# A first-layer bias moved from a fold into the weights to the relus, in a routed graph network and mixture of experts

**Profiler page.** One profiled execution on the slowest core, in us unless ns is written; L12 is line 12 of the kernel. 1 busy time (PEld: TensorE's weight loads), 2 busy tenths in 40 slices (PEclk: granted clock), 3 DMA queues, 4 the chain that ended last, 5 costly groups with the idle time before them and its releaser, 6 DMA issues.

```text
span 818.6 us, 25604 instructions
## 1 busy us (share of the span) xinstructions
PE 765.7 (94%) x6705; PEld 742.1 (91%) x6721; DVE 539.1 (66%) x3035; ACT 390.9 (48%) x1011; POOL 292.7 (36%) x385
## 2 busy tenths in 40 slices
PE   4999899899349999999999999999999999999996
PEld 2679899899249999999999999999999999999996
DVE  4479899899616666666666666666666666666664
ACT  4479899797123343434343333434343434343341
POOL 4027777677712222222222222222222222222222
PEclk9999999999559999999999999999999999999999
DMA  7235545444361341213553131316346653164100
GB/s 238 60 79 156 156 127 153 133 146 168 117 188 37 96 132 55 80 49 95 147 150 93 37 94 34 94 38 204 103 122 189 180 153 103 48 208 135 43 18 1
DMA packets 68172, 91.34 MB, mean 112 GB/s; under 512 B 12654, under 2 KB 36602, under 8 KB 68129
## 3 DMA queue, kind: packets, MB, share of 16 engines
q1 hardware_dynamic: 56482, 72.30, 31.1%
q0 software_dynamic: 9056, 17.33, 5.9%
q10 hardware_dynamic: 2592, 1.25, 0.5%
HBM read 212.73 MB, written 23.19 MB: 288 GB/s over the span
## 4 chain that ended last, share of the span: by engine, by line
PE 77%; DVE 12%; issue 4%; ACT 2%; ACTq 2%; POOL 1%; DMA 1%; SPq 0%; POOLq 0%; DVEq 0%
PE bank L1105 17%; PE bank L1113 17%; PE bank L1122 17%; PE bank L1131 17%; PE bank L1097 2%; DVE ystat L690 2%; DVE xstat L675 1%; DVE rows_s L739 1%; DVE which L769 1%; PE bank L1034 1%; PE bank L1041 1%; PE bank L1058 1%; PE bank L1057 1%; ACTq L618 1%; ACT n_s L564 1%
## 5 line engine op out<-in xcount | busy, mean ns | idle before, releaser
L538 POOL DMA_INDIRECT out_rows<-y_s,xin x155 | 152.7, 985 | 432.2 <-DVE y_s L948 403.2
L937 DVE SCALAR_TENSOR_TENSOR half_y<-bank,weight,skip_ab 128x128 f32<-128x128 f32 x155 | 54.4, 351 | 173.8 <-PE bank L1131 173.8
L1105 PE MATMUL bank<-xT,w1a 128*128 128x128 f32 x1240 | 164.8, 276 | 3.2 <-DMA w1a<-w_fold 3.2
L1122 PE MATMUL bank<-w2a,h_a 128*128 128x128 f32 x1240 | 164.4, 276 | 0.8 <-issue 0.8
L1113 PE MATMUL bank<-xT,w1b 128*128 128x128 f32 x1240 | 164.6, 276 | 0.0
L1131 PE MATMUL bank<-w2b,h_b 128*128 128x128 f32 x1240 | 163.9, 275 | 0.0
L521 POOL DMA_INDIRECT routed_rows<-rows_s,place_i x128 | 125.5, 980 | 85.3 <-DVE place_i L802 50.6
L1105 PEld LDWEIGHTS bank<-xT,w1a 128*128 128x128 f32 x1240 | 151.7, 193 | 3.5 <-issue 3.5
L1122 PEld LDWEIGHTS bank<-w2a,h_a 128*128 128x128 f32 x1240 | 151.5, 193 | 1.0 <-issue 1.0
L1113 PEld LDWEIGHTS bank<-xT,w1b 128*128 128x128 f32 x1240 | 151.5, 193 | 0.0
L1131 PEld LDWEIGHTS bank<-w2b,h_b 128*128 128x128 f32 x1240 | 150.9, 192 | 0.1
(11 more groups left out here) (136 smaller groups left out, 924.8 us busy)
## 6 DMA issues: line engine op xcount, KB each, us to landing
w2a<-in_w SPq DMA_DIRECT2D x155, 320.0 KB
w2b<-in_w SPq DMA_DIRECT2D x155, 320.0 KB
w1a<-w_fold SPq DMA_DIRECT2D x155, 256.0 KB
w1b<-w_fold SPq DMA_DIRECT2D x155, 256.0 KB
xin<-routed_rows SPq DMA_DIRECT2D x155, 68.0 KB, 1.9
x_in<-in_x SPq DMA_DIRECT2D x32, 256.0 KB
adj_in<-in_adj SPq DMA_DIRECT2D x32, 256.0 KB, 2.8
out_rows<-y_s,xin POOLq DMA_INDIRECT x155, 2.4
```

The source lines that it names most:

```text
L538: pool.indirect_dma_start(out=out, out_offset=bass.IndirectOffsetOnAxis(ap=xin[:, r, META_ID:META_ID + 1].bitcast(I32), axis=0), in_=y_s[: ...
L937: nc.vector.scalar_tensor_tensor(out=half_y[:, :], in0=ps_y[p][:, 0:P], scalar=weight[:, q, 0:1], in1=skip_ab[:, :], op0=ALU.mult, op1=ALU ...
L1105: last = nc.tensor.matmul(blk(ps_ha[p], k), w1a[p][:, k * P:(k + 1) * P], xT[:, p, :], start=True, stop=True)
L1122: last = nc.tensor.matmul(ps_y[p][:, 0:P], h_a[:, p, k * P:(k + 1) * P], w2a[p][:, k * P:(k + 1) * P], start=k == 0, stop=k == HC - 1)
```

**Timings so far.**

| what | value |
|---|---|
| time, median of 3 runs | 821.31 us (819.6 to 821.34) |
| time of the profiled execution | 820.39 us |
| its span | 818.6 us |
| TensorE busy, 250 to 800 us | 549.20 of 550 us |
| VectorE busy, 250 to 800 us | 343.02 us |
| ScalarE busy, 250 to 800 us | 219.11 us |
| VectorE, 128x128 from a bank with a column (half_y) | 351 ns |
| VectorE, relu of 128x512 (h_b) | 692 ns |
| ScalarE, relu of 128x512 (h_a) | 597 ns |

**Computes.**

```python
def gnn(x, adj, W_rel, b_rel, W_root, gamma, beta):
    h = layer_norm(x, gamma, beta)
    conv = (adj @ h) @ W_rel.T + b_rel + h @ W_root.T
    return x + relu(conv)

def ffn(x, Wg, bg, W1, b1, W2, b2):            # 8 experts, hidden 512
    s, idx = top_k(x @ Wg.T + bg, 2)
    p = softmax(s)
    out = 0
    for e in range(8):
        h = relu(x @ W1[e].T + b1[e])
        out += combine(p, idx)[..., e:e+1] * (h @ W2[e].T + b2[e])
    return out

x = x + gnn(layernorm(x), adj, ...)
x = x + ffn(layernorm(x), ...)
```

**Patch.** W1 and b1 come laid side by side: behind the 512 columns of W1 stand four columns, one for each 128 hidden units, that hold b1. The fold, its buffers, its loads, its stores and the scratch tensor are gone, and the 1 that was added to the turned row too. Each relu becomes four, of 128 columns each, with a column of the weight buffer as bias. The buffer is therefore read until the relu has ended, and the load that overwrites it waits for the relu (ha_ready, hb_ready), no longer for the products. In the step ahead of the first, VectorE computes the first group's scales before the second group's sums.

```diff
@@ loads of the weights (SyncE) @@
-                at_least(sp, ha_done, s - 1)
-                sp.dma_start(w1a[p][:, :], w1_fold[bass.ds(a, 1), :, :].rearrange("a p c -> p (a c)"),
+                at_least(sp, ha_ready, s - 1)
+                sp.dma_start(w1a[p][:, :], w1b[bass.ds(a, 1), :, :].rearrange("a p c -> p (a c)"),
                              cond=new).then_inc(w1a_loaded[p], 16)
...
-                at_least(sp, hb_done, s - 1)
-                sp.dma_start(w1b[p][:, :], w1_fold[bass.ds(b + 1, 1), :, :].rearrange("a p c -> p (a c)"),
+                at_least(sp, hb_ready, s - 1)
+                sp.dma_start(w1b_s[p][:, :], w1b[bass.ds(b + 1, 1), :, :].rearrange("a p c -> p (a c)"),
@@ relu of expert a (ScalarE) @@
-                nc.scalar.activation(h_a[:, p, :], ps_ha[p][:, :], ACT.Relu).then_inc(ha_ready, 1)
+                for k in range(HC):
+                    last = nc.scalar.activation(h_a[:, p, k * P:(k + 1) * P], ps_ha[p][:, k * P:(k + 1) * P], ACT.Relu,
+                                                bias=w1a[p][:, H + k:H + k + 1])
+                last.then_inc(ha_ready, 1)
@@ relu of expert b (VectorE) @@
-                nc.vector.tensor_scalar(h_b[:, p, :], ps_hb[p][:, :], 0.0, None, ALU.max).then_inc(hb_ready, 1)
+                for k in range(HC):
+                    last = nc.vector.tensor_scalar(h_b[:, p, k * P:(k + 1) * P], ps_hb[p][:, k * P:(k + 1) * P],
+                                                   w1b_s[p][:, H + k:H + k + 1], 0.0, ALU.add, ALU.max)
+                last.then_inc(hb_ready, 1)
@@ turned row (ScalarE) @@
-                nc.scalar.activation(xT[:, p, :], ps_xT[p][:, 0:P], ACT.Copy, bias=1.0).then_inc(xT_ready, 1)
+                nc.scalar.activation(xT[:, p, :], ps_xT[p][:, 0:P], ACT.Copy).then_inc(xT_ready, 1)
@@ fold (TensorE, VectorE, SyncE) @@
-                nc.tensor.matmul(ps_fold[:, :], negmean[:, :], w1_raw[:, e, :], start=True, stop=False)
-                nc.tensor.matmul(ps_fold[:, :], mean_row[0:1, :], b1_s[0:1, e, :], start=False, stop=True).then_inc(fold_done, 1)
...
-                nc.vector.tensor_tensor(w1_new[:, e, :], w1_raw[:, e, :], ps_fold[:, :], ALU.add).then_inc(fold_ready, 1)
...
-                sp.dma_start(w1_fold[e], w1_new[:, e, :]).then_inc(fold_stored, 16)
@@ first step of the first stage (VectorE) @@
-                now(x_stats, -2)
+                first = isinstance(t, int) and c < 0
+                if not first:
+                    now(x_stats, -2)
                 if x_too or y_too:
                     recip(t, c, x_too, y_too)
                 now(x1, 2)
                 if x_too or y_too:
                     shifts(t, c, x_too, y_too)
+                if first:
+                    now(x_stats, -2)
```

More of the change, by code:

```diff
@@ L14, with build_gnn_moe @@
 EPS = 1e-5
-def build_gnn_moe(nc, x, adj_t, w_rel, b_rel, w_root, gamma, beta, w_gate, b_gate, w1, b1, w2b, out):
+def build_gnn_moe(nc, x, adj_t, w_rel, b_rel, w_root, gamma, beta, w_gate, b_gate, w1b, w2b, out):
     P = 128
@@ L25, in build_gnn_moe @@
     E = w_gate.shape[1]
-    H = w1.shape[2]
-    HC = H // P
+    HC = w1b.shape[2] // (P + 1)
+    H = HC * P
     PAIR = [(a, b) for a in range(E) for b in range(a + 1, E)]
@@ L39, in build_gnn_moe @@
     routed = nc.dram_tensor("routed_rows", [ROWS, ROW], F32).ap()
-    w1_fold = nc.dram_tensor("w1_fold", [E, P, H], F32).ap()
     with ExitStack() as ctx:
@@ L51, in build_gnn_moe @@
         ps_conv = bank[2:4]
-        ps_fold = ps_spare
         ps_ha, ps_hb, ps_y, ps_xT = bank[0:2], bank[2:4], bank[4:6], bank[6:8]
@@ L110, in build_gnn_moe @@
         place_i = sb("place_i", [P, RING, GB], I32)
[L113 to L116, removed]
         ends = sb("ends", [P, PAIRS], I32)
@@ L134, in build_gnn_moe @@
         xin = sb("xin", [P, RING, ROW])
-        w1a = [sb(f"w1a{i}", [P, H]) for i in range(2)]
-        w1b = [sb(f"w1b{i}", [P, H]) for i in range(2)]
+        w1a = [sb(f"w1a{i}", [P, H + HC]) for i in range(2)]
+        w1b_s = [sb(f"w1b{i}", [P, H + HC]) for i in range(2)]
         w2a = [sb(f"w2a{i}", [P, H + P]) for i in range(2)]
@@ L156, in build_gnn_moe @@
         bias_loaded = sem("bias_loaded")
-        w1_raw_loaded = [sem(f"w1_raw_loaded{i}") for i in range(E // 2)]
         pool_step = sem("pool_step")
@@ L199, in build_gnn_moe @@
         scattered = [sem(f"scattered{i}") for i in range(RING)]
-        fold_done = sem("fold_done")
-        fold_ready = sem("fold_ready")
-        fold_stored = sem("fold_stored")
         lengths_done = sem("lengths_done")
@@ L244, in build_gnn_moe @@
         SP_FILLS = 10
-        N_CONST = 27
+        N_CONST = 26
         N_CODES = PAIRS + 3 + (E - 2) + (E - 2) + 1
@@ L280, in build_gnn_moe @@
         A_FULL, A_LAG = 5, 4
-        def fold_of(t, c):
-            return c if isinstance(t, int) and 0 <= c < E // 2 else None
         def run_a(eng, step):
@@ L335, in step @@
                     load_adj(t, c + 2)
[L336 to L341, removed]
             run_a(sp, step)
@@ L361, in _ @@
                              allow_slow_non_contiguous=True).then_inc(table_ready, 16)
-            sp.wait_ge(fold_stored, 16 * E)
             sp.wait_ge(table_ready, 16 * 3)
@@ L447, in _ @@
             make(nc.gpsimd.memset(negmean[:, :], -1.0 / P))
-            make(nc.gpsimd.memset(mean_row[:, :], 1.0 / P))
             make(nc.gpsimd.memset(fill[:, :], 0.0))
@@ L802, in place_int @@
                     nc.vector.tensor_reduce(place_i[:, r, :], placed[:, :, :], X, ALU.add).then_inc(place_ready, 1)
-            def fold_add(e):
-                dve.wait_ge(fold_done, e + 1)
-                nc.vector.tensor_tensor(w1_new[:, e, :], w1_raw[:, e, :], ps_fold[:, :], ALU.add).then_inc(fold_ready, 1)
             x_stats(0, 0)
@@ L844, in step @@
                     meta_norm(t, c)
-                if isinstance(t, int) and fold_of(t, c - 1) is not None:
-                    fold_add(2 * fold_of(t, c - 1) + 1)
                 now(x_aggr, -2)
@@ L856, in step @@
                 now(codes, 3)
-                if fold_of(t, c) is not None:
-                    fold_add(2 * fold_of(t, c))
                 now(buckets, 3)
@@ L1069, in step @@
                 now(turn_x1, 2)
-                if fold_of(t, c) is not None:
-                    fold(2 * fold_of(t, c))
                 now(rel_root, 0)
                 now(gate, 2)
-                if fold_of(t, c) is not None:
-                    fold(2 * fold_of(t, c) + 1)
             pe.wait_ge(pool_step, N_CONST)
@@ L1086, in _ @@
             pe.wait_ge(tiles_ready, 1)
-            pe.wait_ge(fold_ready, E)
             nc.tensor.matmul(ps_spare[0:PAIRS, 0:P], tiles_bf[:, :], first_bf[:, :], start=True, stop=True).then_inc(tilesT_done, 1)
@@ L1112, in first_b @@
                 for k in range(HC):
-                    last = nc.tensor.matmul(blk(ps_hb[p], k), w1b[p][:, k * P:(k + 1) * P], xT[:, p, :], start=True, stop=True)
+                    last = nc.tensor.matmul(blk(ps_hb[p], k), w1b_s[p][:, k * P:(k + 1) * P], xT[:, p, :], start=True, stop=True)
                 last.then_inc(hb_done, 1)
@@ L1161 @@
     w2 = np.reshape(np.transpose(np.reshape(L0_ffn_W2, (n_exp, d, chunks, 128)), (0, 3, 2, 1)), (n_exp, 128, hidden))
+    w1 = np.transpose(L0_ffn_W1, (0, 2, 1))
+    b1 = np.transpose(np.reshape(L0_ffn_b1, (n_exp, chunks, 128)), (0, 2, 1))
     b2 = np.broadcast_to(np.reshape(L0_ffn_b2, (n_exp, 1, d)), (n_exp, 128, d))
@@ L1172 @@
         "b_gate": L0_ffn_bg,
-        "w1": np.transpose(L0_ffn_W1, (0, 2, 1)),
-        "b1": L0_ffn_b1,
+        "w1": np.concatenate([w1, b1], axis=2),
         "w2": np.concatenate([w2, b2], axis=2),
```

**Predicted.** TensorE's chain, with the fold's products, was taken to bound the start, nearly always busy GpSimd the first stage, and full TensorE the second. 821.3 - 11 + 1 gave about 811 us, 8 times in 10 between 800 and 825 us.

**Outcome.** The edit saved 1.6% of the run time.

The changed kernel took 808.05 us (median of 4 runs, 806.91 to 809.79) against 821.2 us for the kernel before (4 runs). The ratio is 0.9839, with a 95% interval of 0.9818 to 0.986: 13.15 us or 1.6% less by the medians. The prediction was 811 us within 800 to 825 us, and faster.

A forecast was written before the change was run, and what follows sets the result against it.

The forecast's parts named there:

- The step from the start to the end: First stage: GpSimd is nearly always busy from its first scatter, so the start's gain should shift both stages.
- The size of that gain: Start of the first stage: removing the fold's products gains 11 us, an estimate, with the gaps closed only partly.
- the earlier scales: Start of the first stage: the first group's scales come about 1.5 us sooner.
- The discount: Start of the first stage: ScalarE's normalisations (1.66 us for four), its copies and slow first products limit the gain to 11 us.
- The fit of the relus: Second stage: four pieces fit, 1.40 us in 1.47 on VectorE, 1.1 in 1.59 on ScalarE; 155 tiles cost nothing.
- The rival of the prediction: Second stage: pieces take 1.66 us for four, 155 tiles lose 23 us, kernel ends at 833 us; slower had 0.16.
- The cost of the later loads: Second stage: weight loads start about 1 us later; some w2a loads may land late at expert changes, 1 us in all.

The follow-up runs named there:

- another execution with the changed kernel's first stage and the row as late: The changed kernel with W1's loads waiting for the products again and a zeros column as bias, b1 left out: 804.14 us, ratio 0.9801.
- the three kernels of the experiments: The changed kernel with the fold's products put back (823.84 us), with VectorE's old order (811.6 us), or with early loads and no b1 (804.14 us).
- two more executions with this second stage: The changed kernel with the fold's sixteen products put back (823.84 us), and the changed kernel with VectorE's old order ahead of the first step (811.6 us).

**Why the prediction was right, and which terms were mis-sized.**

**The main cause** is that the fold's sixteen products no longer stand in TensorE's order ahead of the first groups. With these products alone put back into the changed kernel, on data already there and with no loads, additions or stores, the kernel took 823.84 us instead of 808.05 us. Its second stage began at 236.65 us instead of 219.52 us, 17.1 us later. Not all of that is the products: a small bias row, b_rel, landed 0.7 us later in that execution, and another execution with the changed kernel's first stage and the row as late began its second stage 1.3 us later. So the products are worth 15.8 to 16.4 us. The order of VectorE ahead of the first step is the small part: the old order alone put back moved the first normalisation from 9.72 to 11.76 us, 0.70 us of it from the same row, and the start of the second stage by 0.4 to 1.0 us when the row is taken off in the same two ways. Together that is 16.2 to 17.4 of the 17.8 us by which the second stage did start sooner; no run here parts the rest.

**The step from the start to the end held, but not all of its reason.** The prediction said that GpSimd, nearly always busy from its first scatter, would carry a gain at the start through the whole first stage. The first scatter moved from 53.8 to 37.1 us and the last from 228.5 to 210.5 us; the block between kept its length (174.7 and 173.4 us, and 172.8 to 175.1 us in the three kernels of the experiments). That GpSimd sets this pace is not shown. From 100 to 150 us of the changed kernel its instructions were busy for 37.20 of 50 us, and it stood another 9.6 us between scatters without a wait that the profile shows; TensorE was busy for 46.78, VectorE for 46.08 and ScalarE for 44.16 us. Which of them holds the others, no run here shows.

**The size of that gain was set too low.** The prediction read 16.5 us for seven pairs of the fold's products from the chain of waits, left an eighth to come (1.9 us, as long as the one before it), added 1.5 us for the earlier scales, and then counted only 11 us, because ScalarE's normalisations and the slow first products would leave gaps. The chain had the better number: of its 18.4 us for eight pairs, 15.8 to 16.4 us were gained. ScalarE did become busy without a break (9.90 of the 10 us from 20 to 30 us), but the pipeline still passed the early steps that much faster. The discount was an estimate without a row behind it, and the term that it made, 11 us, measured 17.8 us.

**The fit of the relus held.** The prediction gave ScalarE's four pieces 1.1 us in a slack of 1.59 us (from the start of the relu to TensorE's load of its result), and VectorE's 1.40 us in 1.47 us. They took 1.15 and 1.13 us. Two errors cancelled on ScalarE: a piece took 369 ns, not the 0.28 us of a plain copy, but pieces in a row overlap, so four were done in 1.15 us and not in 1.48 us. VectorE's pieces overlap too: 344 ns each, four in 1.13 us. "ScalarE: Activation LUTs" of the Trainium skill, section "What ACT_TABLE_LOAD costs", says that a column operand adds about 93 ns to an activation and that activations back to back overlap by about 93 ns; by its figures a piece of 128 columns with a bias column would take about 387 ns, an estimate. The trace agrees to some 20 ns on the length, and shows an overlap of about 110 ns, not 93 ((4 x 369 - 1150) / 3). The rival of the prediction, that a bias column makes four pieces as slow as four normalisations (1.66 us), did not happen: those have a column for the scale as well and read another memory, and no run here parts the two.

**The cost of the later loads was right in kind and mis-sized.** The prediction said that loads waiting for the relus start about 1 us later and that some w2a loads may land late, 1 us in all. The second stage lost 4.4 us (581.3 to 585.7 us). w2a itself waits for no relu; it stands in one queue behind the loads of W1, which now do (w1b's issue waited for the relu of expert b 95 times in the second stage). In the kernel before, a w2a load in a tile where the first expert changes was issued 3.33 us ahead of its use (629.49 and 632.82 us), and TensorE did not wait. In the changed kernel TensorE would have come 2.06 us after the issue, and came 3.42 us after it, having waited 1.36 us. Seven such waits make 3.5 us against 1.0 us before, and the group of products after a wait shows 1.13 us on the chain instead of 0.89 us. With the loads waiting for the products again and the same four pieces (b1 left out), the waits were 0.4 us, the second stage 580.7 us and the kernel 804.14 us. So the pieces are free and the loads are the loss. Its size varies: in two more executions with this second stage the waits were 4.4 and 5.1 us and the stage took 586.6 and 586.7 us. The late w2a loads were named and priced at 1 us without a count of the waits; that term is the one that was mis-sized.

Gain and loss were both larger than forecast: 11 less 1 was predicted, 17.8 less 4.4 is what the spans show. The two errors, 6.8 and 3.4 us, pull against each other. Either alone would have stayed inside the range of 800 to 825 us, so the range did not need luck; that 808.05 us lies only 3 us from the 811 us named is in part luck.

**What to carry to other kernels.**

Products of a preparation that stand in a full engine's order at the head of a pipeline cost most of their time (here 15.8 to 16.4 of 18.4 us), however little they are of the total, when what follows starts later because of them and does not catch up (here the block of scatters, 172.8 to 175.1 us long in every kernel). When a buffer gets a second reader, look at every load that queues behind the one that waits for it, in the tile where most is loaded at once: the ordinary tile, where nothing is loaded, shows no loss. A number read from the chain of waits should be cut down only by another row.

**What the runs showed of the hardware that was not expected.**

TensorE's first products ran at about half the later pace for a time that differed between the kernels, while the profile's granted clock stood at 1.00 for that whole time. Eight products of 128 by 128 took 2.08 us at 13.72 us in the changed kernel and 1.16 us at 18.79 us. In the kernel before they took 2.08 us at 17.96 us and 1.91 us at 20.26 us, and four turns took 1.12 us at 12.82 us and 0.66 us at 24.81 us. So the slow stretch ended by about 17 us in one and about 24 us in the other, though TensorE was busier in the one that stayed slow longer (10.86 of 10.9 us from 12.8 to 23.7 us, against 4.60 of 5.8 us from 11.4 to 17.2 us in the changed kernel). At the start of the second stage eight such products took 2.05 us as well, after TensorE had been busy for 0.47 of 20.5 us, and there the granted clock did read 0.50, the lower of its two levels, 1.2 GHz. So a granted clock of 1.00 did not mean the full pace at the start of these kernels; the durations have to be read. What ends the slow stretch, no run here shows.

The landing of one small row, b_rel, differs by 0.7 us between executions of kernels that load it in the same way (its first use at 7.65 to 8.36 us). VectorE waits for it ahead of the first scales, so it stands on the chain of the changed kernel with 3.56 us. Between two executions with the same first stage, 0.71 us at the row went with 1.6 us at the first scatter: differences of this size between single profiles are not by themselves the work of a change.
